# Scan stage rebuilt: convolution folded into the projection, B and C spread by one-hot bf16 passes, decay kept in PSUM, step input on GpSimd, state sums on TensorE

**Profile.** One profiled execution on the slowest core, in us unless ns is written; L12 is line 12 of the kernel. 1 busy time (PEld: TensorE's weight loads), 2 busy tenths in 40 slices (PEclk: granted clock), 3 DMA queues, 4 the chain that ended last, 5 costly groups with the idle time before them and its releaser, 6 DMA issues. The chain is left out here.

```text
span 5220.5 us, 122864 instructions
## 1 busy us (share of the span) xinstructions
PE 4584.1 (88%) x46082; PEld 3341.0 (64%) x46082; DVE 3892.9 (75%) x7005; ACT 3194.3 (61%) x5984; POOL 3719.3 (71%) x2895
## 2 busy tenths in 40 slices
PE   5577777486993899999999999999999999999996
PEld 3455556354771677767776777667776777677775
DVE  5699999455663777777777777777777777777774
ACT  3523322123551677777777777777777777777774
POOL 1367667103114988989888898888988889898893
PEclk9799999697996999999999999999999999999998
DMA  0000000003331111111111111111111111111111
GB/s 17 1 0 0 0 0 0 9 1 57 57 48 53 37 37 33 36 46 40 37 32 47 45 31 37 36 43 45 31 37 42 45 38 30 49 30 37 38 30 50
DMA packets 173191, 167.33 MB, mean 32 GB/s; under 512 B 124909, under 2 KB 154870, under 8 KB 161785
## 3 DMA queue, kind: packets, MB, share of 16 engines
q1 hardware_dynamic: 169592, 159.74, 13.1%
q10 hardware_dynamic: 3072, 0.40, 0.1%
HBM read 23.39 MB, written 4.22 MB: 5 GB/s over the span
## 5 line engine op out<-in xcount | busy, mean ns | idle before, releaser
L1709 PE MATMUL l_ps_w<-l_Wqkv,l_sT 128*128 128x512 f32 x2304 | 1206.1, 612 | 44.0 <-DVE l_t L2048 40.0
L2199 POOL TENSOR_TENSOR l_qk<-l_qk,l_t 128x512 f32<-128x512 f32 x768 | 976.5, 1277 | 346.9 <-DVE l_t L2048 346.0
L2210 POOL TENSOR_TENSOR l_rn<-l_n,l_half 128x16 f32<-128x16 f32 x384 | 1159.7, 3020 | 32.0
L2219 POOL TENSOR_TENSOR l_qk<-l_qk,l_rn 128x512 f32<-128x512 f32 x768 | 818.7, 1077 | 21.6 <-POOL l_qk L2199 0.4
L1898 ACT ACTIVATE l_sq<-l_ps_w 128x512 f32<-128x512 f32 x768 | 461.1, 600 | 427.5 <-PE l_ps_w L1709 425.2
L612 POOL TENSOR_TENSOR m_part<-m_hc 128x512 f32<-128x512 f32 x128 | 346.6, 2708 | 370.8 <-DVE m_hc L575 357.2
L515 ACT ACTIVATE m_dA<-m_DELTA,m_A 128x255 f32 (+1 forms) x512 | 217.8, 496 | 503.4 <-DVE m_hs L564 503.4
L2046 DVE TENSOR_TENSOR l_qk<-l_ps_w,l_ownq 128x512 f32<-128x512 f32 x384 | 263.3, 686 | 345.3 <-ACT l_sq L1898 344.5
L2033 DVE TENSOR_REDUCE l_n<-l_sq 128x8 f32<-128x512 f32 x768 | 503.0, 676 | 22.3 <-ACT l_sq L1898 22.2
L1719 PE MATMUL l_ps_t<-ident,l_qk 128*128 128x128 f32 x3072 | 478.2, 278 | 31.7 <-POOL l_qk L2219 14.6
L1709 PEld LDWEIGHTS l_ps_w<-l_Wqkv,l_sT 128*128 128x128 f32 x2304 | 379.7, 192 | 188.2 <-DVE l_t L2048 69.3
(11 more groups left out here) (278 smaller groups left out, 10677.5 us busy)
## 6 DMA issues: line engine op xcount, KB each, us to landing
l_Vs<-l_V SPq DMA_DIRECT2D x96, 768.0 KB, 5.4
l_Vs<-l_V SPq DMA_DIRECT2D x96, 128.0 KB, 5.3
l_Wqkv<-in_w_qkv_dram SPq DMA_DIRECT2D x12, 768.0 KB, 4.8
a_qs<-a_qs SPq DMA_DIRECT2D x96, 64.0 KB
a_ks<-a_ks SPq DMA_DIRECT2D x32, 192.0 KB
l_xs<-X SPq DMA_DIRECT2D x96, 64.0 KB
l_xf<-X SPq DMA_DIRECT2D x96, 64.0 KB
l_xs<-X SPq DMA_DIRECT2D x96, 63.5 KB
```

The source lines that it names most:

```text
L1709: nc.tensor.matmul(ps_w[j % 2][:, :], sT[:, t * P:t * P + P], Wqkv[:, c * CH:c * CH + CH], start=True, stop=True).then_inc(qkv_made, 1)
L2199: nc.gpsimd.tensor_tensor(qk[:, 4 * t + c, :], qk[:, 4 * t + c, :], t2[c % 2][:, :], ALU.add).then_inc(roped, 1)
L2210: nc.gpsimd.tensor_tensor(rn[:, t, heads], n2[:, t, heads], half[:, :], ALU.pow).then_inc(powed, 1)
L2219: nc.gpsimd.tensor_tensor(v, v, rn[:, t, HC * c:HC * c + HC].unsqueeze(2).to_broadcast([P, HC, D]), ALU.mult).then_inc(scaled, 1)
```

**Timings so far.**

| stretch of the profiled execution (5,222.31 us, span 5,220.5 us) | length us | PE busy us | DVE busy us | ACT busy us | POOL busy us | granted clock |
|---|---|---|---|---|---|---|
| load, moments, weights, 0 to 39 | 39 | 0.77 | 16.19 | 1.89 | 14.10 | 1.00 |
| pipeline over sequences, 39 to 113 | 74 | 58.66 | 41.89 | 34.09 | 0.00 | 0.88 |
| its end and softplus, 113 to 175 | 62 | 35.01 | 21.67 | 35.94 | 0.00 | 0.67 |
| softplus and first scans, 175 to 237 | 62 | 33.74 | 45.83 | 32.87 | 25.59 | 0.79 |
| scan, 250 to 927 | 677 | 496.73 | 645.94 | 199.20 | 475.31 | 0.92 |
| the other three blocks, 960 to 5,220 | 4,260 | 3,944.61 | 3,097.42 | 2,886.21 | 3,184.92 | 0.96 |

**Reference program.**

```python
x = x + _L0_attn_ref(_layernorm(x), ...)
xz = einsum('hbld,hed->hble', xh, in_proj_w)           # 16 -> 2*Di per head
u, z = xz[..., :Di], xz[..., Di:]
uc = conv_b + sum(up[:, :, k:k + L, :] * conv_w[:, :, k] for k in range(K))   # causal
uc = silu(uc)
dt, Bm, Cm = split(einsum('hbld,hed->hble', uc, x_proj_w))    # R, N, N
delta = softplus(einsum('hblr,hdr->hbld', dt, dt_proj_w) + dt_proj_b)
A = -exp(A_log)
def step(h, inp):                                      # along the 256 steps
    d, b, c, uu = inp
    h = exp(d[..., None] * A) * h + (d * uu)[..., None] * b
    y = sum(h * c, axis=-1)                            # over the N states
    return h, y
y = (y + uc * D) * silu(z)
out = einsum('hbld,hod->hblo', y, out_proj_w)
```

**Modification.** The load of x moves into the scan stage, in four parts with their own moments. Block weights are placed by VectorE from a few compact loads, multiplied by masks from the identity. The four taps are multiplied into the projection's weights, and the two small projections behind the step become one (Wraw). The scan goes in 256 units of two states (2 x 256 columns), all 16 sequences written out. B and C are projected once a sequence in compact form, split into three bf16 terms, moved by DMA onto 96 partitions, and spread by one-hot bf16 matmuls. The decay is written to PSUM; ScalarE copies B to SBUF; GpSimd makes the step input and its product with B; VectorE scans and multiplies by C; TensorE adds the states and the skip term in PSUM by identity matmuls. The diff's core, new lines only:

```diff
+ # phase 1, TensorE
+ for k in range(K):
+     for g in range(G):
+         rows = slice(64 * g, 64 * g + 64)
+         nc.tensor.matmul(ps_u[b % 2][g][:, 0:SEQ], Wuk[rows, k, :], xnT[b % 2][rows, k:k + SEQ],
+                          start=(k == 0), stop=(k == K - 1), skip_group_check=True)
+ for g in range(G):
+     rows = slice(64 * g, 64 * g + 64)
+     ins = nc.tensor.matmul(ps_u[b % 2][g][:, SEQ:], Wz[rows, :], xnT[b % 2][rows, K - 1:], ...)
...
+ ins = nc.tensor.matmul(ps_e[b % 2][:, g * SEQ:g * SEQ + SEQ], Wraw[:, g, :], UC[:, g, b * SEQ:b * SEQ + SEQ], ...)
+ # ScalarE: per sequence xnT copy, two Silu for UC, two for ZS, two Identity for DELTA;  VectorE: |DELTA|
+ nc.vector.scalar_tensor_tensor(out=tail[:, :, seq], in0=DELTA[:, :, seq], scalar=-1.0, in1=DELTA[:, :, seq],
+                                op0=ALU.mult, op1=ALU.max).then_inc(abs_done, 1)
...
+ # softplus and scan, one block; ScalarE
+ for g, hf in ORDER:                       # four pieces of 2,048 columns
+     nc.scalar.activation(tail[:, g, piece(hf)], tail[:, g, piece(hf)], ACT.Exp, scale=-1.0)
+ ...
+ for i, (g, hf) in enumerate(ORDER):
+     nc.scalar.activation(tail[:, g, piece(hf)], tail[:, g, piece(hf)], ACT.Ln, bias=1.0)
+ keep_b(0); keep_b(1); decay(0)
+ for k in range(UNITS):
+     if k + 2 < UNITS: keep_b(k + 2)       # nc.scalar.copy(Bs[k % 3], ps_B[k % 2])
+     if k + 1 < UNITS: decay(k + 1)        # 2x Exp, DELTA -> ps_dA[k % 2], waits for scan k - 1
+     if k % PER == 7: high_part(k // PER + 1)          # T1 = bf16(ps_m)
+ # VectorE
+ for k in range(UNITS + 8):
+     b, at = divmod(k, PER)                # PER = 16 units a sequence, CH = 8 a group
+     if k and at % CH == 2 and k // CH: gate(...)      # yT = ps_y * ZS
+     if k < UNITS: scan(k)                 # hs = scan(ps_dA[k % 2], dBu[k % 3])
+     if 1 <= k <= UNITS: weight(k - 1)     # hc[k % 3] = ps_C[k % 2] * hs[k % 2]
+     if at == 5: add_out(b - 1)
+     if at == 8: rest_part(b + 1)          # rest = ps_m - T1
+ # GpSimd
+ for k in range(UNITS):
+     inputs(k)                             # dBu[k % 3] = Bs[k % 3] * broadcast(du[g])
+     if at == 4: step_input(b, 1)          # du = DELTA * UC
+     if at == 8: low_parts(b + 1)          # T2 = bf16(rest), T3 = rest - T2
+     if at == 12: step_input(b + 1, 0)
+ # SyncE: per sequence 12 DMAs of 32 partitions, T1..T3 -> stack[b % 2]
+ # TensorE
+ for k in range(UNITS + 6):
+     repeat_b(k + 2)                       # 2 one-hot bf16 matmuls, 96 rows x 256 columns -> ps_B
+     repeat_c(k)                           # the same -> ps_C
+     sums(k - 2)                           # ps_y += ident @ hc[:, j, :], j = 0, 1 (fp32); skip @ UC first
+     if at == 4: out_proj(b - 1)
+     if at == 6: project_bc(b + 1)
```

More of the change, by code:

```diff
@@ L175, in selective_scan @@
         DELTA = sb("DELTA", [P, G, TOK])
[L176 to L230, removed]
+        tail = sb("tail", [P, G, TOK])
@@ L234, in selective_scan @@
+        loaded, x_in = sem("loaded"), [sem(f"x_in{i}") for i in range(PARTS)]
+        places, placed = sem("places"), sem("placed")
+        LOADS = 16 * 9
         with ExitStack() as inner:
@@ L236, in isb, with ips @@
                 return inner.enter_context(nc.sbuf_tensor("m1_" + name, shape, F32))
-            def ips(name, cols):
+            def ips(name, cols=512):
                 return inner.enter_context(nc.psum_tensor("m1_" + name, [P, cols], F32))
[L241 to L245, removed]
@@ L253, in sequences @@
[L253 to L261, removed]
-            with nc.Block() as block:
+            mean, rstd = isb("mean", [P, TILES]), isb("rstd", [P, TILES])
@@ new lines, in selective_scan @@
+            Wu, Wuk, Wz = isb("Wu", [P, P]), isb("Wuk", [P, K, P]), isb("Wz", [P, P])
+            Wdx, Wdt = isb("Wdx", [P, G, R * HG]), isb("Wdt", [R * HG, G, P])
+            WdxT, Wraw = isb("WdxT", [R * HG, G, P]), isb("Wraw", [P, G, P])
+            xn = [isb(f"xn{i}", [P, TPS, P]) for i in range(2)]
+            xnT = [isb(f"xnT{i}", [P, K - 1 + SEQ]) for i in range(2)]
+            ps_x = [ips(f"ps_x{i}") for i in range(2)]
+            ps_u = [[ips(f"ps_u{i}{g}") for g in range(G)] for i in range(2)]
@@ new lines, in selective_scan, with _ @@
+            with nc.Block() as block:
+                @block.sync
+                def _(sp):
+                    for i in range(PARTS):
+                        at = slice(i * PT, i * PT + PT)
+                        sp.dma_start(X[:, at, :], x_dram[:, at, :]).then_inc(x_in[i], 16)
+                        if i == 0:
+                            sp.dma_start(in_d[:, :], in_w.rearrange("h c e -> (h c) e")).then_inc(loaded, 16)
+                            sp.dma_start(taps[:, :, :, :].rearrange("p g m k -> p (g m k)"),
+                                         conv_w.rearrange("(a h) d k -> a (h d k)", a=1).to_broadcast([P, H * DI * K])
+                                         ).then_inc(loaded, 16)
+                            sp.dma_start(xpw[:, :, :], xp_w.rearrange("(g h) d e -> (h d) g e", g=G)).then_inc(loaded, 16)
+                            sp.dma_start(out_d[:, :, :], out_w.rearrange("(g h) d o -> (h d) g o", g=G)).then_inc(loaded, 16)
+                            sp.dma_start(dt_d[:, :, :], dt_w.rearrange("(g h) r d -> (h r) g d", g=G)).then_inc(loaded, 16)
+                            for dst, src in ((convb, conv_b), (dtb, dt_b), (dsk, d_skip)):
+                                with nc.allow_non_contiguous_dma(reason="small"):
+                                    sp.dma_start(dst[:, :], src.rearrange("(g h) d -> (h d) g", g=G)).then_inc(loaded, 16)
+                            sp.dma_start(A[:, :, :], a_log.rearrange("(g h) d n -> (h d) g n", g=G)).then_inc(loaded, 16)
+                    sp.wait_ge(loaded, LOADS)
+                @block.gpsimd
+                def _(pool):
+                    nc.gpsimd.memset(half[:, :], -0.5).then_inc(half_set, 1)
+                    for x in xnT:
+                        nc.gpsimd.memset(x[:, 0:K - 1], 0.0).then_inc(pads, 1)
+                    pool.wait_ge(half_set, 1)
+                    for i in range(PARTS):
+                        pool.wait_ge(var_ready, i + 1)
+                        nc.gpsimd.tensor_tensor(rstd[:, i * PT:i * PT + PT], var[:, :], half[:, :], ALU.pow).then_inc(rstd_ready, 1)
@@ L276, in norm @@
                                                     ALU.subtract, ALU.mult).then_inc(normed, 1)
[L278 to L300, removed]
-                    norm(0)
-                    sequences(dve, turn)
+                    def absolute(b):
+                        seq = slice(b * SEQ, b * SEQ + SEQ)
+                        dve.wait_ge(raw_ready, G * b + G)
+                        nc.vector.scalar_tensor_tensor(out=tail[:, :, seq], in0=DELTA[:, :, seq], scalar=-1.0, in1=DELTA[:, :, seq],
+                                                       op0=ALU.mult, op1=ALU.max).then_inc(abs_done, 1)
@@ new lines, in _ @@
+                    nc.vector.tensor_tensor(m16[:, :], m8[:, 0:HG], m8[:, HG:], ALU.add).then_inc(places, 1)
+                    for s in range(TERMS):
+                        rows = slice(DI * s, DI * s + DI)
+                        nc.vector.tensor_copy(onehot[rows, :, :].rearrange("p n (h d) -> p n h d", h=HG),
+                                              ident[rows, rows].rearrange("p (n h) -> p n h", h=HG).unsqueeze(3).to_broadcast(
+                                                  [DI, 8, HG, DI])).then_inc(placed, 1)
@@ new lines, in _ @@
+                    dve.wait_ge(places, 4)
+                    dve.wait_ge(loaded, LOADS)
+                    block_of = lambda m, w, n: m[:, :].unsqueeze(2).to_broadcast([w, HG, n])
+                    within = lambda v, w, n: v.unsqueeze(1).to_broadcast([w, HG, n])
+                    for dst, src in ((Wu, in_d[:, 0:DI]), (Wz, in_d[:, DI:])):
+                        nc.vector.tensor_tensor(dst[:, :].rearrange("p (h d) -> p h d", h=HG), within(src, P, DI),
+                                                block_of(m16, P, DI), ALU.mult).then_inc(places, 1)
@@ new lines, in _ @@
+                    dve.wait_ge(places, 6)
+                    for g in range(G):
+                        rows = slice(64 * g, 64 * g + 64)
+                        nc.vector.tensor_tensor(Wuk[rows, :, :], Wu[rows, :].unsqueeze(1).to_broadcast([64, K, P]),
+                                                taps[rows, g, :, :].rearrange("p m k -> p k m"), ALU.mult).then_inc(places, 1)
+                    moments(0)
+                    norm(0)
+                    norm(1)
+                    for g in range(G):
+                        nc.vector.tensor_tensor(Wbc[:, g, :].rearrange("p (x h) -> p h x", h=HG), within(xpw[:, g, R:], P, 2 * N),
+                                                block_of(m32, P, 2 * N), ALU.mult).then_inc(placed, 1)
+                        nc.vector.tensor_tensor(Wo[:, g, :].rearrange("p (h o) -> p h o", h=HG), within(out_d[:, g, :], P, DH),
```

(273 more changed lines are left out.)

323 lines of the change are left out of this document (94 added, 229 removed).

**Predicted.** VectorE was taken to bound the scan stage, 256 units of 1.88 us; 5,221 us less 200 us there and 55 us ahead of the first scan gives about 4,965 us, range 4,920 to 5,025 us.

**Outcome.** Run time went down by 3.9%.

The kernel after takes 5,018.91 us (median of 4 runs, 5,013.11 to 5,020.18), the kernel before, run beside it, 5,223.22 us; the ratio is 0.9606 (95% interval 0.959 to 0.9623). That is 204 us less, inside the stated range but 54 us above the predicted 4,965 us.

The account below looks back on a forecast made before the run.

Parts of the forecast that it names:

- The strongest way to the other side: Scan stage: GpSimd still blocked by the scan, 256 units of 2.8 us, kernel near 5,255 us; slower by over 0.2%: 0.03.
- short waits at sequence borders: Scan stage: with only such waits beside VectorE's work, the stage takes 530 us, some 200 us less.
- VectorE's busy terms: Scan stage, per unit of 512 elements: scan 1.20 us and product with C 0.68 us, so 1.88 us.
- Two terms off the limit: Scan stage, per unit: TensorE about 1.3 us and GpSimd 1.1 to 1.3 us, both below VectorE's 1.88 us.
- TensorE becomes the limit there: Ahead of the scan: TensorE sets the pace, first scan near 145 us instead of 199.3 us, gaining 50 to 60 us.
- about 6 us a sequence: Ahead of the scan: the time claimed for TensorE, as the limit there, per sequence.

**Why the prediction was right on the side and 54 us off.**

The prediction was that VectorE limits the scan, that handing its product of B with the step input to GpSimd shortens the scan stage from about 730 to 530 us, that the first scan comes at 145 us instead of 199.3 us, and that the kernel takes 4,965 us. The kernel took 5,018.9 us instead of 5,223.2 us.

**The main cause of the gain is the product that left VectorE.** The scan stage fell from 734.2 to 578.2 us, 156 of the 204 us. With that product alone put back on VectorE the stage took 675.5 us and the kernel 5,113.8 us, 95 us more. This is the net worth: as changed, the move also brought waits of about 69 us. In a run in which these waits were removed by a later place of GpSimd's split, the kernel took 4,945.3 us, 168 us below the one with the product on VectorE. The operations that left VectorE or became shorter, in the kernel before from 235 to 950 us:

```profile
L554 DVE TENSOR_TENSOR m_dBu<-m_ps_B,m_du 128x1024 f32<-128x1024 f32 x120 | 144.2, 1201 | 5.5 <-DVE m_du L550 5.4
L537 DVE TENSOR_TENSOR m_yT<-m_yT,m_ZS 128x256 f32<-128x256 f32 x31 | 39.4, 1271 | 3.4
L550 DVE TENSOR_TENSOR m_du<-m_DELTA,m_UC 128x256 f32 x26 | 37.1, 1427 | 0.0
```

What VectorE lost, by busy time and with those before 235 us: B products 153.8 us, step inputs 44.7 us, and 43.5 us of 56.8 us of gate and skip products; what it got: 16 us more for the scans and C products in halves, and 10.9 us for the split. What the step inputs and the gates are worth each was not tried apart.

**The strongest way to the other side did not happen, and the decay in PSUM is a part of the reason.** The rival was a GpSimd still slowed to about 2.7 us per 128x512 operation beside the scan, and a kernel of 5,255 us. GpSimd's product took 1.28 us. With the decay tiles back in SBUF and nothing else changed, GpSimd's product took 1.92 us, the scan 1.51 us instead of 1.22 us, and the kernel 5,081.2 us (one run). So the contention is real in this kernel but worth 62 us, against the 290 us between the rival's 5,255 us and the forecast; it would not have made the change slower. Why it stays so far below the 2.70 us of the kernel before was not tried; that was another operation, a sum, which took 1.51 us there in a stretch without the scan. The Trainium skill, page "SBUF — State Buffer", section "Who interferes with whom", says that a VectorE instruction with two SBUF inputs contends with a GpSimd instruction that reads SBUF, and one with at most one SBUF input, outside the two-port modes, does not; the pair of runs agrees, 1.92 against 1.28 us.

**The step that failed in the scan stage is "short waits at sequence borders" (530 us; measured 578.2).** VectorE's busy terms were right: scan 1.22 us and C product 0.67 us against 1.20 and 0.68. The waits were neither short nor at the borders: they came in the middle of each sequence but the last, before the scan of its unit 9 of 16. GpSimd's split of the next sequence's B and C stood behind its product of unit 8, and needs a remainder that VectorE makes at its own unit 8. GpSimd took its instructions as written: it stood still for 4.8 us, used up its lead of products, then split for 1.8 us; the scan waited 3.2 us, 15 times, 48.2 us in all. TensorE stood as well for 4.1 us, ran at half its clock afterwards (granted 0.50 for 3.4 us; a pair of spreads 0.61 us instead of 0.38 us), and the scan waited 20.9 us more for decays. Moving the split behind the product of unit 10 removed both waits and brought 73.6 us: stage 511.6 us, kernel 4,945.3 us. Without these waits the stage is 18 us below the forecast, which had allowed about as much for them. That the lower clock, and not the stop alone, makes the waits for decays is read from the timeline; it was not tried apart.

**Two terms off the limit were put too low.** Per unit TensorE was to need about 1.3 us and GpSimd 1.1 to 1.3 us. In the stage of the run without the waits, at granted clock 0.99, TensorE was busy 418.4 us, 1.63 us per unit, and GpSimd 368.6 us, 1.44 us. The forecast took the 0.43 us of one profile record for a whole fp32 sum, but each fp32 matmul stands as two records, and two sums took 1.03 us at the full clock; a one-pass spread took 0.19 us, not a quarter of 0.43 us. The product on GpSimd took 1.28 us, not 1.08 us. Both engines stay below VectorE's 1.88 us, as forecast, but with less room than it gave them.

**The step that failed ahead of the scan is "TensorE becomes the limit there" (145 us; measured 164.0).** TensorE stood idle there for 39.4 us in 15 waits for the norm. VectorE takes the absolute value of a sequence's step before the norm of a later one; the step comes last from ScalarE, ScalarE needs TensorE's projection, and TensorE needs the norm: a ring through three engines once a sequence, about 7.3 us long, at a mean granted clock of 0.81. With the absolute value one sequence later, the ring was open, TensorE busy 95% of the steady part at clock 1.00, the first scan at 110.8 us and the kernel at 4,964.8 us. So the price of "about 6 us a sequence" for TensorE was also mis-sized: in that run it did one in about 3.6 us.

**That the time lies within the stated range is in part luck.** The two misses add up to 64 us. 12.7 us came back from stages behind the scan, for which the forecast had nothing; without them the kernel would have taken about 5,032 us, above the range's end of 5,025 us.

**What stays open.** These 12.7 us lie in stages that were not changed: from the first norm of the attention over all positions to its end the kernel before took 406.2 us, the kernel after and the four runs with one edit each 391 to 394 us. The waits there are spread over many instructions; the cause was not tried. Also, about 0.1 us per unit before the scan, 25 us in all in the run with the later split, has no releaser in the profile.

**What to carry to other kernels.**

When work is handed to an engine with a ring of buffers, look at what else stands in that engine's instruction order: one instruction that waits for the engine it feeds uses up the whole lead, and moving it by two places was worth 74 us here, more than a third of what the whole change gained. Check each pipeline for a step that is done early without need, like an absolute value queued ahead of the next norm: it can close a ring through three engines. A product on GpSimd beside VectorE's scan was priced here by where the scan's operands lie (1.28 us with one in PSUM, 1.92 us with both in SBUF).

**What the runs showed of the hardware that was not expected.**

Two sets of fp32 matmuls on the upper and the lower 64 rows ran at the same time. In the run that takes the absolute value of a sequence's step one sequence later, one sequence's TensorE work reads in part (start us, length us):

```profile
63.28 2.00 PE L330 MATMUL m_ps_u<-m_xnT,m_Wuk 64*128 64x256 f32 x16
...
65.11 0.60 PE L334 MATMUL m_ps_u<-m_xnT,m_Wz 64*128 64x256 f32 x4
...
65.64 1.13 PE L342 MATMUL m_ps_e<-m_UC,m_Wraw 128*128 128x256 f32 x4
```
